# A graph kernel on one core: edges stored densely, the send stage on 17 tiles of a chunk, padded blocks copied in the middle stage

## What was changed

The sort now scatters the source-ordered records to a dense array, `edges`: the edges of a chunk lie one behind the other in a section of 17 x 128 places, and only the start of a chunk's section is rounded up. The array is filled with empty records first, 155,648 of 32 bytes where the part of `slots` that was filled had 72,576. The send stage takes a dense section of 17 tiles, in groups of 6, 6 and 5: a one-hot of all 126 nodes of the chunk for each tile (17 transposes instead of one, 17 small products instead of three), 17 products of 126 columns into one accumulator instead of 21 of 6 columns, and 17 scatters instead of 21. The middle and the last stage still read `slots`. Its blocks are now made by SyncE: for each section 21 DRAM-to-DRAM copies of 128 records of 32 bytes each, whose source address is read from a row of block starts. Sections 0 and 1 are copied inside the send stage, the others in the middle stage, one section ahead of the load. The loads of `drows` in the middle stage are issued from ScalarE's queue in place of SyncE's. The middle and the last stage need one more small VectorE operation for each one-hot (the node's number less the chunk's first).

```diff
+DT = 17
+DROWS = P * DT
+MAXD = NC + E // DROWS + 1
+SEND_GROUPS = ((0, 6), (6, 12), (12, DT))
+FILLS = 64
+EDGE_ROWS = -(-(MAXD * DROWS + (E // P + 2) * P) // (FILLS * P)) * (FILLS * P)
...
-            sp.dma_start(slots_dram[0:FIXED * SROWS, :].rearrange("(s p b) w -> p s (b w)", p=P, b=BPC),
+            sp.dma_start(edges_dram[:, :].rearrange("(s p b) w -> p s (b w)", p=P, b=EMPTY),
                          empty_s[:, :, :].rearrange("p b w -> p (b w)").unsqueeze(1)
-                         .to_broadcast([P, FIXED, BPC * SREC])).then_inc(tables_empty, 16)
+                         .to_broadcast([P, FILLS, EMPTY * SREC])).then_inc(tables_empty, 16)
...
             with act.Fori(FIXED, upto) as s:
-                act.dma_start(slots_dram[bass.ds(s * SROWS, SROWS), :].rearrange("(p b) w -> p (b w)", b=BPC),
-                              empty_s[:, :, :].rearrange("p b w -> p (b w)")).then_inc(more_empty, 16)
                 act.dma_start(drows_dram[bass.ds(s * SROWS, SROWS), :].rearrange("(p b) w -> p (b w)", b=BPC),
                               empty_d[:, :, :].rearrange("p b w -> p (b w)")).then_inc(more_empty, 16)
-                act.wait_ge(more_empty, (s - (FIXED - 1)) * 32)
+                act.wait_ge(more_empty, (s - (FIXED - 1)) * 16)
             act.sem_inc(sect_set, 1)
...
-                            slots_dram[:, :], bass.IndirectOffsetOnAxis(ap=srow[h][:, t:t + 1], axis=0),
-                            rec[h][:, t, :], None, bounds_check=MAXSEC * SROWS - 1, oob_is_err=False)\
+                            edges_dram[:, :], bass.IndirectOffsetOnAxis(ap=srow[h][:, t:t + 1], axis=0),
+                            rec[h][:, t, :], None, bounds_check=MAXD * DROWS - 1, oob_is_err=False)\
...
-                        basecol[:, k:k + 1], None, ALU.add))
-                    link(nc.vector.tensor_scalar(pg_hi[k][:, :, :], pg[k][:, :, :], 256 * MAGIC, -256 * MAGIC,
+                    if k == 0:
+                        link(nc.vector.tensor_tensor(
+                            pg[k][:, :, :].rearrange("l t h -> l h t"), pref[k][:, :, bass.ds(g * GT, GT)],
+                            first[:, :].unsqueeze(2).to_broadcast([LO, HI, GT]), ALU.add))
+                    else:
+                        link(nc.vector.tensor_scalar(
+                            pg[k][:, :, :].rearrange("l t h -> l h t"), pref[k][:, :, bass.ds(g * GT, GT)],
+                            basecol[:, k:k + 1], None, ALU.add))
+                    link(nc.vector.tensor_scalar(pg_hi[k][:, :, :], pg[k][:, :, :], 512 * MAGIC, -512 * MAGIC,
...
-                for c, a in ((0, jn[0]), (6, jn[1]), (7, jn[1])):
+                for c, a in ((0, key_i[0]), (6, jn[1]), (7, jn[1])):
...
+def pad_blocks(nc, sp, k, s, edges_dram, slots_dram, copied):
+
+    c = sp.value_load(k.walk[0:1, 0, bass.ds(s, 1)], min_val=0, max_val=NC)
+    layer = sp.value_load(k.walk[0:1, 1, bass.ds(s, 1)], min_val=0, max_val=(E // P + 1) * P)
+    _, firsts = nc.values_load_multi_w_load_instructions(
+        k.starts[0:1, bass.ds(c * BPC, BPC)], engines=[sp.engine], min_val=0, max_val=MAXD * DROWS)
+    for b, first in enumerate(firsts):
+        sp.dma_start(slots_dram[bass.ds(s * SROWS, SROWS), :].rearrange("(p b) w -> b p w", b=BPC)[b, :, :],
+                     edges_dram[bass.ds(first + layer, P), :]).then_inc(copied, 16)
 
...
-        slot = sb("slot", [P, BPC, SREC])
-        oh = sb("oh", [P, BPC, NB])
-        ohT = sb("ohT", [CN, P])
-        bd = sb("bd", [CN, BPC, TROW])
...
+        slot = sb("slot", [P, DT, SREC])
+        node = sb("node", [P, DT])
+        oh = sb("oh", [P, DT, CN])
+        ohT = sb("ohT", [CN, DT * P])
+        table = sb("table", [CN, TROW])
...
-            with sp.Fori(1, sections) as s:
+            sp.wait_ge(starts_in, 16)
+            for s in range(2):
+                sp.wait_ge(slot_used, s + 1)
+                load_slots(s + 1)
+                pad_blocks(nc, sp, k, s, edges_dram, slots_dram, copied)
+                sp.wait_ge(copied, (s + 1) * (BPC * 16))
+                if s == 0:
+                    sp.dma_start(k.slot[:, :, :].rearrange("p b w -> p (b w)"),
+                                 slots_dram[0:SROWS, :].rearrange("(p b) w -> p (b w)", b=BPC)).then_inc(first_in, 16)
+            with sp.Fori(3, sections) as s:
                 sp.wait_ge(slot_used, s)
+                sp.nop(nofuse=True)
                 load_slots(s)
             sp.wait_ge(h1_set, 1)
...
             def send(s):
-                for g in range(NGR):
+                for g, (t0, t1) in enumerate(SEND_GROUPS):
                     pool.wait_ge(load_set, s * NGR + (g + 1))
                     pool.wait_ge(posd_set, s * NGR + (g + 1))
                     pool.nop(nofuse=True)
-                    for b in range(GB):
+                    for b in range(t1 - t0):
...
-                pe.wait_ge(oh_set, s + 1)
-                nc.tensor.transpose(bank[0][0:CN, 0:P], oh[:, :, :].rearrange("p b j -> p (b j)"), k.ident[:, :])\
-                    .then_inc(ohT_done, 1)
-                pe.wait_ge(ohT_set, s + 1)
-                for g in range(NGR):
-                    pe.wait_ge(bd_set, s * NGR + (g + 1))
+                for i in range(NT4):
+                    pe.wait_ge(oh_set, s * NGR + groups_of(i))
+                    if i >= 2:
+                        pe.wait_ge(ohT_set, s * NT4 + (i - 1))
+                    elif not first:
+                        pe.wait_ge(ohT_set, s * NT4)
+                    for t in range(4 * i, min(4 * i + 4, DT)):
+                        last = nc.tensor.transpose(bank[i % 2][0:CN, (t - 4 * i) * P:(t - 4 * i + 1) * P], oh[:, t, :],
+                                                   k.ident[:, :])
+                    last.then_inc(ohT_done, 1)
+                pe.wait_ge(table_set, s + 1)
+                for g, (t0, t1) in enumerate(SEND_GROUPS):
+                    pe.wait_ge(ohT_set, s * NT4 + (t1 + 3) // 4)
                     if not first:
                         pe.wait_ge(load_set, s * NGR - (NGR - 1 - g))
-                    nc.tensor.matmul(bank[1 + g][:, 0:GB * TROW], ohT[:, :],
-                                     bd[:, g * GB:(g + 1) * GB, :].rearrange("n b f -> n (b f)"),
-                                     start=True, stop=True).then_inc(spread_done, 1)
+                    for t in range(t0, t1):
+                        last = nc.tensor.matmul(bank[2 + g][:, (t - t0) * TROW:(t - t0 + 1) * TROW],
+                                                ohT[:, t * P:(t + 1) * P], table[:, :], start=True, stop=True)
+                    last.then_inc(spread_done, 1)
                 if not first:
                     pe.wait_ge(t1_set, s)
-                for g in range(NGR):
+                for g, (t0, t1) in enumerate(SEND_GROUPS):
                     pe.wait_ge(bas_set, s * NGR + (g + 1))
-                    for b in range(g * GB, (g + 1) * GB):
-                        last = nc.tensor.matmul(bank[4][0:K + 1, b * NB:(b + 1) * NB], bas[g][:, b - g * GB, :],
-                                                oh[:, b, :], start=True, stop=True)
+                    for t in range(t0, t1):
+                        last = nc.tensor.matmul(bank[5][0:K + 1, 0:CN], bas[:, t, :], oh[:, t, :],
+                                                start=(t == 0), stop=(t == DT - 1))
                 last.then_inc(t1_done, 1)
                 pe.wait_ge(t1_set, s + 1)
                 if not first:
                     pe.wait_ge(acc_set, s)
-                nc.tensor.matmul(bank[5][0:CN, 0:HID + 1], t1[:, :], w1[:, :], start=True, stop=True)\
+                nc.tensor.matmul(bank[6][0:CN, 0:HID + 1], basT[:, :], w1[:, :], start=True, stop=True)\
...
-                link(nc.vector.tensor_tensor(oh[:, :, :], k.iota_j[:, :].unsqueeze(1).to_broadcast([P, BPC, NB]),
-                                             slot[:, :, 0:1].to_broadcast([P, BPC, NB]), ALU.is_equal))
-                dve.sem_inc(oh_set, 1)
-                for g in range(NGR):
+                link(nc.vector.tensor_tensor(node[:, :], slot[:, :, 0:1].rearrange("p b o -> p (b o)"),
+                                             k.secbase[1][:, bass.ds(s, 1)].to_broadcast([P, DT]), ALU.subtract))
+                for t0, t1 in SEND_GROUPS:
+                    nc.vector.tensor_tensor(
+                        oh[:, t0:t1, :], k.iota_bj[:, :].unsqueeze(1).to_broadcast([P, t1 - t0, CN]),
+                        node[:, t0:t1].unsqueeze(2).to_broadcast([P, t1 - t0, CN]), ALU.is_equal).then_inc(oh_set, 1)
+                if not first:
+                    dve.wait_ge(spread_done, s * NGR)
+                nc.vector.tensor_copy(table[:, :], k.tab_a[:, bass.ds(c, 1), :].rearrange("n c f -> n (c f)"))\
...
+def node_in_chunk(nc, k, t, s):
+
+    return nc.vector.tensor_tensor(t.node[:, :], t.slot[:, :, 0:1].rearrange("p b o -> p (b o)"),
+                                   k.secbase[0][:, bass.ds(s, 1)].to_broadcast([P, BPC]), ALU.subtract)
+
```

(182 more changed lines are left out.)

186 lines of the change are left out of this document (113 added, 73 removed).

## The program it belongs to

```python
# layer 0, attention over the edges that share dst
e = leaky_relu(el[src] + er[dst], 0.2)
ee = exp(e - segment_max(e, dst)[dst])
alpha = ee / segment_sum(ee, dst)[dst]
agg = segment_sum(feat[src] * alpha, dst)          # then a GRU, x = x + ...

# layer 1, degree-1 splines with 5 knots a coordinate, 125 products of knots
def spline_conv(x, row, col, basis, idx, W, b):    # row = src, col = dst
    z = einsum('ni,kio->nko', x, W).reshape(N * K, Fout)
    msg = einsum('es,eso->eo', basis, z[col[:, None] * K + idx])
    return segment_sum(msg, row) / max(deg, 1) + b

h = elu(spline_conv(ones, row, col, basis, idx, stn1_w, stn1_b))
h = elu(spline_conv(h, row, col, basis, idx, stn2_w, stn2_b))
t = elu(h @ stn3_w + stn3_b) @ stn4_w + stn4_b
basis2, idx2 = spline_basis(clip(pseudo + t[col] - t[row], 0, 1))
return spline_conv(x, row, col, basis2, idx2, conv_w, conv_b)
```

## Where the time went without the edit

| | before |
|---|---|
| median of three runs (lowest to highest) | 3123.96 us (3120.92 to 3126.24) |
| profiled execution | 3117.8 us, span 3116.1 us |
| busy share of the span | TensorE 60%, VectorE 56%, GpSimd 64%, ScalarE 17% |
| scatters of the sort stage (392) | GpSimd busy 399.8 us |
| scatters of the send stage (525) | GpSimd busy 527.4 us |
| gathers of the middle stage (525) | GpSimd busy 535.0 us |
| gathers of the last stage (525) | GpSimd busy 518.8 us |

### Its profile

One profiled execution on the slowest core, in us unless ns is written; L12 is line 12 of the kernel. 1 busy time (PEld: TensorE's weight loads), 2 busy tenths in 40 slices (PEclk: granted clock), 3 DMA queues, 4 the chain that ended last, 5 costly groups with the idle time before them and its releaser, 6 DMA issues. The chain is left out here.

```text
span 3116.1 us, 44444 instructions
## 1 busy us (share of the span) xinstructions
PE 1855.2 (60%) x12379; PEld 1409.6 (45%) x12379; DVE 1737.5 (56%) x5756; ACT 537.7 (17%) x1484; POOL 1997.5 (64%) x2002
## 2 busy tenths in 40 slices
PE   6210000424444444429999999999983566666666
PEld 5210000314444433415566567777753545555554
DVE  6987666433333333346675666566446565666654
ACT  1000000100000000002323322332211222222221
POOL 0277777767777777767675665666301777777774
PEclk9999999985555555559999999999955787788777
DMA  4622222010000000022121111111100111111111
GB/s 145 210 79 80 85 87 61 4 36 15 15 15 15 15 13 15 15 37 54 45 56 42 46 43 42 43 43 44 44 19 10 18 16 18 18 18 18 18 18 14
DMA packets 114676, 126.55 MB, mean 41 GB/s; under 512 B 59783, under 2 KB 89782, under 8 KB 114423
## 3 DMA queue, kind: packets, MB, share of 16 engines
q1 hardware_dynamic: 51120, 88.33, 9.3%
q0 software_dynamic: 62944, 36.28, 7.2%
q10 hardware_dynamic: 548, 1.29, 0.1%
HBM read 100.57 MB, written 27.74 MB: 41 GB/s over the span
## 5 line engine op out<-in xcount | busy, mean ns | idle before, releaser
L1245 POOL DMA_INDIRECT mid_rows<-h1rows,next_index x525 | 535.0, 1019 | 314.8 <-issue 164.6
L1915 POOL DMA_INDIRECT last_rows<-node,next_index x525 | 518.8, 988 | 284.3 <-issue 279.2
L899 POOL DMA_INDIRECT drows<-load,posd x525 | 527.4, 1004 | 169.1 <-issue 159.3
L443 POOL DMA_INDIRECT slots<-rec,srow x392 | 399.8, 1020 | 251.9 <-issue 251.9
L1320 PE MATMUL mid_bank<-mid_sums,w 125*64 125x126 f32 x3200 | 456.8, 471 | 7.4 <-ACT mid_sums L1283 7.4
L1977 PE MATMUL last_bank<-last_mixed,last_bas 128*125 128x192 f32 x1050 | 293.0, 455 | 246.7 <-DVEq L2057 246.7
L959 PE MATMUL send_bank<-oh,bas 128*126 128x6 f32 x1050 | 223.9, 353 | 314.8 <-DVE bas L1035 314.8
L1977 PEld LDWEIGHTS last_bank<-last_mixed,last_bas 128*125 128x125 f32 x1050 | 261.1, 274 | 277.5 <-issue 249.4
L1309 PE MATMUL mid_bank<-mid_mixed,mid_bas 128*125 128x384 f32 x1050 | 351.9, 491 | 57.6 <-DVEq L1414 57.5
L1320 PEld LDWEIGHTS mid_bank<-mid_sums,w 125*64 125x64 f32 x3200 | 321.0, 164 | 136.8 <-ACT mid_sums L1283 15.4
L959 PEld LDWEIGHTS send_bank<-oh,bas 128*126 128x126 f32 x1050 | 222.7, 332 | 331.9 <-issue 331.7
(11 more groups left out here) (301 smaller groups left out, 2233.5 us busy)
## 6 DMA issues: line engine op xcount, KB each, us to landing
blkrow<-key_rows SPq DMA_DIRECT2D x28, 896.0 KB
drow<-drows SPq DMA_DIRECT2D x26, 798.0 KB, 4.6
lorow<-key_rows SPq DMA_DIRECT2D x28, 525.0 KB
drows<-empty_d SPq DMA_DIRECT2D x1, 10773.0 KB, 56.3
drows<-load,posd POOLq DMA_INDIRECT x525, 2.2
mid_rows<-h1rows,next_index POOLq DMA_INDIRECT x525
last_rows<-node,next_index POOLq DMA_INDIRECT x525, 2.5
slots<-rec,srow POOLq DMA_INDIRECT x392
```

The costliest lines, as they stand in the source:

```text
L443: nc.gpsimd.indirect_dma_start(slots_dram[:, :], bass.IndirectOffsetOnAxis(ap=srow[h][:, t:t + 1], axis=0), rec[h][:, t, :], None, bounds_ ...
L899: nc.gpsimd.indirect_dma_start(drows_dram[:, :], bass.IndirectOffsetOnAxis(ap=posd[g][:, b:b + 1], axis=0), load[g][:, b, :], None, bounds ...
L1245: nc.gpsimd.indirect_dma_start(rows[g][:, b, :], None, h1_dram[:, :], bass.IndirectOffsetOnAxis(ap=t.index[g][:, b:b + 1], axis=0)).then_i ...
L1915: nc.gpsimd.indirect_dma_start(rows[g][:, b, :], None, node3_dram[:, :], bass.IndirectOffsetOnAxis(ap=t.index[g][:, b:b + 1], axis=0)).the ...
```

## On the chip

The kernel now needs 4.0% less time.

The changed kernel takes 2995.9 us (median of four runs, 2995.18 to 3000.2) where the kernel before took 3122.44 us in the same comparison (3117.57 to 3126.24): a ratio of 0.9598, with a 95% interval of 0.9585 to 0.9611, or 126.5 us less. The other 9 us by which the medians lie further apart than the pair are not explained.

A forecast was written before the change was run, and what follows sets the result against it. The prediction took GpSimd's scatters to bound the send stage, and TensorE to be busy for most of the middle stage. It summed 3124 - 125 + 8 + 10 + 15 = 3032 us and predicted 3030 us, range 2975 to 3150.

The forecast's parts named there:

- the scatters set the pace of the send stage, at 1.33 us each: Send stage: GpSimd's 525 scatters, busy and idle before them, take 696.5 us, 1.33 us each, and bound the stage.
- 133 us would fall away, and 125 of them stay: Send stage: 100 fewer scatters at 1.33 us save 133 us, of which about 125 us should stay.
- TensorE's new work, estimated at 20 us a section, fits: Send stage: TensorE's 51 small instructions take about 20 us a section at half clock, fitting narrowly within 22.6 us.
- the larger fill costs 8 us in the sort: Sort: filling the larger dense array, early in the sort, adds about 8 us.
- copying two sections inside the send stage costs 10 us: Send stage: copying the first two sections there holds SyncE back and adds about 10 us.
- SyncE needs 21 to 31 us a section for its copies and stays hidden under 36.9: Middle stage: 21 copies at 1.0 to 1.5 us each stay hidden in a section of 36.9 us.
- The slower outcome: Middle stage: copies at 2 us or more delay slot loads, adding 200 us, about 3210 us in all; chance of slower 0.16.
- DMA traffic and late loads cost 15 us in the middle stage: Middle stage: an allowance of 15 us added for DMA traffic and late loads.
- the drows loads from ScalarE's queue cost nothing: Middle stage: issuing the drows loads from ScalarE's queue should add no time.
- the allowance: Send and middle stages: 10 us for copying the first two sections plus 15 us for DMA traffic and late loads.

## Review

### Why the prediction was right: the scatters are GpSimd's time, and the copies stay behind TensorE

The measured outcome is 126.5 us less, and its main cause is the number of scatters in the send stage, 425 instead of 525. This is shown, not only argued: with four more scatters a section added to the changed kernel, and everything else left, it took 3131.09 us where the kernel before took 3123.12 in the same comparison, and the send stage grew from 585.4 to 717.7 us, 1.32 us for each scatter.

- That the scatters set the pace of the send stage, at 1.33 us each: right. Per scatter GpSimd mostly needs 0.97 us and has 0.30 us before the next, and between the first scatter of the stage and the last there is no longer gap, before or after the change.
- That 133 us would fall away, and 125 of them stay: right, the send stage is 122.9 us shorter. The missing 10 us come from three things in the two traces. From the start of the first scatter to that of the last it took 686.0 us and takes 566.9, only 119.1 less, since they follow each other at 1.337 us instead of 1.309. The first of them comes 3.4 us later after the first load. And the first gather of the middle stage follows the start of the last scatter after 5.3 us instead of 12.5, a gain that no run explains.
- That TensorE's new work, estimated at 20 us a section, fits: right with more room than I thought. It was busy for 277 of 460 us, or 13.7 us of a section's 22.7, at a granted clock of 0.73 instead of the 0.50 on which I based the estimate; 0.50 is the lower level, 1.2 GHz, and 0.73 a mean between it and 2.4 GHz. The first rows of a section lay ready 11.1 us before GpSimd took them (1012.81 and 1023.96 us), and making each transpose three times changed the time by 3.7 us only.
- That the larger fill costs 8 us in the sort: the size is right (6.3 us) and the cause is wrong. The first scatter of the sort, at 134.73 us instead of 128.23, waited for VectorE's records, and the fill had landed 35.0 us after its issue at 48.1. VectorE's bookkeeping had grown: between the running counts and the first records it now works out a third set of section numbers and the block starts. The trace shows this order; no run took one of the two away.
- That copying two sections inside the send stage costs 10 us: wrong, it cost nothing that can be seen. SyncE issued the slot load of the fourth section only after both, at 738.70 us, and the scatters kept their pace.
- That SyncE needs 21 to 31 us a section for its copies and stays hidden under 36.9: right, with less room than that. A pass took 26.8 or 29.7 us, of which 9.0 or 11.9 are the reading of addresses and 17.8 the 21 copies, and from one slot load to the next there were only 33.4 us in the first half of the stage and 35.4 in the second. The slower outcome, that a copy costs 2 us or more with its register work, did not come: it cost 1.4 us at most, 0.85 of it the copy. That outcome's own sum was off too: 42 us of copies against 36.9 are 5 us a section, not 8.
- That DMA traffic and late loads cost 15 us in the middle stage: wrong in size, they cost 0. This stretch is 1027.8 us after 1028.2. TensorE is busy for 871 of 907 us there, and SyncE, with its copies done, still waited 3.7 us a section until VectorE released the slot tile. With seven copies more a section this margin was gone, and the kernel took 12.0 us more, not the 30 to 90 that I then expected: a slot load may come some microseconds late before TensorE runs out of work.
- That the drows loads from ScalarE's queue cost nothing: right, and they have to be there. Put back on SyncE's queue they made the kernel 3232.91 us (one execution), slower than before the change: the release of the drow tile then stood in front of the copies.

So the step of the forecast that was mis-sized is the allowance: 25 us for the copies in the send and the middle stage, of which nothing came. Without it the sum is 3007 us, 11 above the measured time; 9 of these are the part by which the medians lie further apart than the profiled pair, and stay open.

### What to carry to other kernels

Where one engine works in a row without gaps, count what is in the row: taking out 19% of its instructions took out 17% of the stage, although TensorE has 1.7 times the matmul records there (2175 for 1275). Work that moves to an engine with idle time costs nothing as long as its longest pass, with the reading of addresses counted, ends before the wait that it had anyway; look at that wait on its queue, 3.7 us here, before adding more. And an in-order queue must not wait for a late release in front of work that the next release depends on.

### What the runs showed of the hardware

A scatter of the send stage takes 0.97 us as a rule, and up to 1.74 us where it overlaps VectorE's comparison for the dense one-hots, three operations of 0.80 to 1.02 us with two operands from SBUF. The timelines of GpSimd and of VectorE after, around one such place:

```profile
801.16 0.97 POOL L1010 DMA_INDIRECT drows<-load,posd  x1 [0.30 <-issue]
802.44 1.73 POOL L1010 DMA_INDIRECT drows<-load,posd  x1 [0.30 <-issue]
804.48 1.28 POOL L1010 DMA_INDIRECT drows<-load,posd  x1 [0.30 <-issue]
806.06 0.97 POOL L1010 DMA_INDIRECT drows<-load,posd  x1 [0.31 <-issue]
...
802.38 2.53 DVE L1129 TENSOR_TENSOR oh<-iota_bj,node 128x756 f32<-128x756 f32 x3
```

In this section the two scatters under the comparison are 0.76 and 0.31 us longer than the others. Before the change the comparison was a single one of 0.29 us. Of the 35 scatters over 1.2 us, where before had 4, 31 overlap this comparison; the other 4, up to 2.37 us, stand at the end of the stage beside VectorE operations of 0.99 to 1.83 us. It fits that the scatters follow each other at 1.337 us instead of 1.309, 0.48 us for 17 of them; no run took the comparison away. The Trainium skill, in "SBUF — State Buffer", section "🔬 SBUF: two separate sides", says that VectorE, in an operation with two inputs from SBUF, and GpSimd, where it reads SBUF too, take a port pair in turn, and that the other one is blocked meanwhile. The trace agrees in part: here it shows 0.76 us of delay beside an operation of about 0.9 us, but 23 scatters of this stage that overlap only VectorE's shorter operations on two SBUF tiles (`rise` and `fall`, 0.41 to 0.45 us) took 0.97 to 0.98 us, with no delay.

The reading of 23 values from SBUF into SyncE's registers, ahead of 21 copies, takes 9.0 to 11.9 us, about 0.4 to 0.5 us each: a third or more of the whole pass. A copy of 128 records of 32 bytes from DRAM to DRAM takes the queue 0.85 us in the middle stage and 0.70 us in the send stage (14.81 us for 21).

TensorE's granted clock in the send stage stood at 0.50 with 259 of 560 us busy, at 0.73 with 277 of 460, at 0.81 with 328 of 460, and at 0.69 with 235 of 460. This looks as if more work brought a higher clock, and it doesn't hold even for one kernel: in ten of twelve executions of the kernel before, the mean over the whole span was 0.924 to 0.927, and in two of them, as in the profiled one, 0.81. By an estimate from the windows, this difference is what the send stage makes when it runs at full instead of half clock: 0.5 of 708 us in a span of 3116 is 0.11. The ten took 3116.36 to 3124.85 us and the two 3125.57 and 3126.66: the clock is worth a few microseconds at most where GpSimd sets the pace. What decides between the two levels no run here shows.
